# A graph convolution moved under the last step of the recurrence, with its banks cleared first in each tick

## The diff under test

Segments of `sweep` can now name the tick at which they begin, and the convolution begins at tick 69 (`CONV`) instead of 80, so that 11 of its ticks run beside the last step. Its stages use one bank each (6, 7 and 5), and so do the last step's transposes (4). VectorE's `add_self` and `to_x` and ScalarE's `keep_HT` and `scale_o`, which read those banks, come first in a tick. The adjacency is loaded into `edges`, group by group after the last aggregation that reads it. The first keys and queries of the attention use bank 4.

```diff
@@ -23,6 +23,7 @@
 VALUES_FROM = 5
 KQ = LOW + HEADS
 UNITS = NG * HEADS
+CONV = NG * (STEPS - 1) + 5
 
 ROW_K = 2 * GW
 TICKS = range(-HEADS - 1, UNITS + HEADS)
...
@@ -50,7 +51,8 @@
 def sweep(*segments, ring=2):
 
     n, spans, start = NG, [], 0
-    for blocks, stages in segments:
+    for blocks, stages, *begin in segments:
+        start = begin[0] if begin else start
         spans.append((start, start + int(blocks * n), stages))
         start += int(blocks * n)
     lead = max([0] + [o for _, _, stages in spans for o, _ in stages])
...
@@ -60,7 +62,7 @@
             for o, stage in stages:
                 t = i + o
                 if begin <= t < end:
-                    stage((t - begin) % n, t % ring, (t - begin) // n)
+                    stage((t - begin) % n, (t - begin) % ring, (t - begin) // n)
 
 
 def build(nc, x_in, adj_in, mask_in, w0_in, b0_in, a_in, ab_in, gw_in, wih_in, whh_in, bih_in, bhh_in,
...
@@ -261,6 +263,10 @@
             n = t - VALUES_FROM + HEADS
             return (n // HEADS, n % HEADS) if 0 <= n < UNITS else None
 
+        def kq_bank(g):
+
+            return 5 - g % 2 if g else 4
+
         @block.sync
         def _(sp):
             for g in range(2):
...
@@ -283,11 +289,10 @@
 
             sweep((1, [(4, by_pairs(load_x)), (2, load_adj)]), ring=4)
 
-            sp.wait_ge(c_glo, NG * (STEPS - 1) + 10)
-
             def load_adj2(g, b, _):
-                back(sp, d_T, g - 1)
-                sp.dma_start(adj4[:, b], adj_dram[:, g]).then_inc(d_ld[b], 16)
+                sp.wait_ge(c_g, NG * (STEPS - 2) + g + 1)
+                back(sp, d_ld[b], (g - b) * 8)
+                sp.dma_start(edges[:, g], adj_dram[:, g]).then_inc(d_ld[b], 16)
 
             sweep((1, [(0, load_adj2)]))
 
...
@@ -380,7 +385,7 @@
                 t = hT_all[:, g].rearrange("p (j e) -> p j e", e=P)
                 pool.tensor_tensor(t, t, bcast(b2row[:, :]), ALU.add).then_inc(d_t1, 1)
 
-            sweep((STEPS, [(0, h_minus_n)]), (1, [(-4, add_b2), (2, ln_pow(D_PH))]), (3 / NG, [(2, ln_pow(E_PH))]))
+            sweep((STEPS, [(0, h_minus_n)]), (1, [(-4, add_b2), (2, ln_pow(D_PH))], CONV), (3 / NG, [(2, ln_pow(E_PH))]))
             pool.wait_ge(d_HT, NG)
 
             def shift(u):
...
@@ -609,7 +614,7 @@
                 for j in range(GW):
                     o = g * GW + j
                     m = maskT[:, bass.ds(o, 1)]
-                    last = dve.scalar_tensor_tensor(x_all[:, g, j], ps[:, 4 + b, j * P:(j + 1) * P], m,
+                    last = dve.scalar_tensor_tensor(x_all[:, g, j], ps[:, 4, j * P:(j + 1) * P], m,
                                                     x_all[:, g, j], ALU.mult, ALU.add)
                 last.then_inc(c_x2, 1)
 
...
@@ -618,7 +623,7 @@
 
                 dve.wait_ge(d_T, g + 1)
                 back(dve, d_HT, g - 1)
-                dve.tensor_tensor(adjTd_s[:, b], ps[:, 6 + b].rearrange("p (j e) -> p j e", e=P), bcast(ident[:, :]),
+                dve.tensor_tensor(adjTd_s[:, b], ps[:, 6].rearrange("p (j e) -> p j e", e=P), bcast(ident[:, :]),
                                   ALU.add).then_inc(d_adjT, 1)
 
             def relu_add(g, b, _):
...
@@ -637,9 +642,10 @@
                 dve.tensor_tensor(MK[g].rearrange("p (j e) -> p j e", e=P), along(ident[:, 0:GW]),
                                   along(ident[:, GW:2 * GW]), ALU.add).then_inc(e_c, 1)
 
-            sweep((STEPS, [(1, split_h), (0, candidate), (-1, new_state), (1, low_g), (-3, to_x)]),
-                  (1, [(-3, constant_rows), (2, ln_stats(D_PH, lambda g, b: dve.wait_ge(c_x2, g + 1))), (-5, relu_add), (0, add_self),
-                       (1, ln_shift(D_PH, True))]),
+            sweep((1, [(0, add_self)], CONV),
+                  (STEPS, [(-3, to_x), (-1, new_state), (1, split_h), (0, candidate), (1, low_g)], 0),
+                  (1, [(-12, constant_rows), (2, ln_stats(D_PH, lambda g, b: dve.wait_ge(c_x2, g + 1))), (-5, relu_add),
+                       (1, ln_shift(D_PH, True))], CONV),
                   (3 / NG, [(2, ln_stats(E_PH, lambda g, b: dve.wait_ge(d_x3, g + 1))), (1, ln_shift(E_PH))]))
 
 
...
@@ -851,13 +857,13 @@
 
                 act.wait_ge(d_HT, g + 1)
                 back(act, d_o, g - 1)
-                act.activation(flat(HTd_s[:, b]), ps[:, 2 + b], ACT.Copy).then_inc(d_HTk, 1)
+                act.activation(flat(HTd_s[:, b]), ps[:, 7], ACT.Copy).then_inc(d_HTk, 1)
 
             def scale_o(g, b, _):
 
                 act.wait_ge(d_o, g + 1)
                 for j in range(GW):
-                    last = act.activation(hT_all[:, g, j * P:(j + 1) * P], ps[:, b, j * P:(j + 1) * P], ACT.Copy,
+                    last = act.activation(hT_all[:, g, j * P:(j + 1) * P], ps[:, 5, j * P:(j + 1) * P], ACT.Copy,
                                           scale=deg[:, g, j:j + 1])
                 last.then_inc(d_t, 1)
 
...
@@ -872,8 +878,9 @@
                 if graphs[-1] == GW - 1:
                     last.then_inc(ln_h, 1)
 
-            sweep((STEPS, [(1, high_h), (-2, keep_nat), (0, reset), (-3, keep_g), (1, high_g), (0, candidate_and_update)]),
-                  (1, [(-2, keep_HT), (0, ln_apply(D_PH, hd_s, lambda t: back(act, d_HT, t - NG * D_PH - 1), True)), (-3, scale_o)]),
+            sweep((1, [(-2, keep_HT), (-3, scale_o)], CONV),
+                  (STEPS, [(1, high_h), (-2, keep_nat), (0, reset), (-3, keep_g), (1, high_g), (0, candidate_and_update)], 0),
+                  (1, [(0, ln_apply(D_PH, hd_s, lambda t: back(act, d_HT, t - NG * D_PH - 1), True))], CONV),
                   (3 / NG, [(0, lambda g, b, _: apply_e(g, range(GW)))]))
 
 
...
@@ -1074,9 +1081,10 @@
                     back(pe, c_nat, t - 1)
                 else:
                     pe.wait_ge(c_nat, NG * (STEPS - 1))
-                    back(pe, c_x2, g - 1)
-                for j in range(GW):
-                    last = pe.transpose(ps[:, 4 + b, j * P:(j + 1) * P], hT_all[:, g, j * P:(j + 1) * P], ident[:, :])
+                    back(pe, c_x2, g)
+                bank = 4 + b if l < STEPS - 1 else 4
+                for j in range(GW):
+                    last = pe.transpose(ps[:, bank, j * P:(j + 1) * P], hT_all[:, g, j * P:(j + 1) * P], ident[:, :])
                 last.then_inc(c_T, 1)
 
             def step_trans(g, b, l):
...
@@ -1105,35 +1113,32 @@
             def d_trans(g, b, _):
 
                 pe.wait_ge(d_ld[b], (g - b) * 8 + 16)
-                back(pe, d_adjT, g - 1)
+                back(pe, d_adjT, g)
                 if isinstance(g, int) and g == 0:
                     pe.wait_ge(c_gk, NG * (STEPS - 1))
                 for j in range(GW):
-                    last = pe.transpose(ps[:, 6 + b, j * P:(j + 1) * P], adj4[:, b, j], ident[:, :])
+                    last = pe.transpose(ps[:, 6, j * P:(j + 1) * P], edges[:, g, j], ident[:, :])
                 last.then_inc(d_T, 1)
 
             def d_agg(g, b, _):
 
                 pe.wait_ge(d_adjT, g + 1)
                 pe.wait_ge(ln_h, NG * D_PH + g + 1)
-                back(pe, d_HTk, g - 1)
-                if isinstance(g, int) and g == 0:
-                    pe.wait_ge(c_t2, NG * STEPS)
-                    pe.wait_ge(c_sz, NG * STEPS)
-                for j in range(GW):
-                    last = pe.matmul(ps[:, 2 + b, j * P:(j + 1) * P], hd_s[:, b, j], adjTd_s[:, b, j], start=True, stop=True)
+                back(pe, d_HTk, g)
+                for j in range(GW):
+                    last = pe.matmul(ps[:, 7, j * P:(j + 1) * P], hd_s[:, b, j], adjTd_s[:, b, j], start=True, stop=True)
                 last.then_inc(d_HT, 1)
 
             def d_project(g, b, _):
 
                 pe.wait_ge(d_HTk, g + 1)
-                back(pe, d_t, g - 1)
-                for j in range(GW):
-                    last = pe.matmul(ps[:, b, j * P:(j + 1) * P], HTd_s[:, b, j], W2T[:, :], start=True, stop=True)
+                back(pe, d_t, g)
+                for j in range(GW):
+                    last = pe.matmul(ps[:, 5, j * P:(j + 1) * P], HTd_s[:, b, j], W2T[:, :], start=True, stop=True)
                 last.then_inc(d_o, 1)
 
             sweep((STEPS, [(0, gate_products), (-2, c_agg), (-2, last_trans), (-1, step_trans)]),
-                  (1, [(1, d_trans), (-1, d_agg), (-2, d_project)]))
+                  (1, [(-2, d_project), (-1, d_agg), (1, d_trans)], CONV))
 
 
             def logits(u):
...
@@ -1183,7 +1188,9 @@
 
             def transpose_he(g):
 
-                bank = 5 - g % 2
+                bank = kq_bank(g)
+                if g == 1:
+                    pe.wait_ge(e_kqlo, 1)
                 pe.wait_ge(ln_h, NG * E_PH + g + 1)
                 back(pe, e_o, g - 2)
                 for j in range(GW):
```

(10 more changed lines are left out.)

## What the kernel has to compute

```python
h = relu(layernorm(x)); x = x + attention_by_exp(h, adj)          # A
h = relu(layernorm(x))                                            # B, C
for l in range(5):
    m = einsum('bnd,de->bne', h, weight[l])
    agg = einsum('bij,bid->bjd', adj != 0, m)
    h = gru_cell(agg, h, w_ih, w_hh, b_ih, b_hh)
x = x + h * nodemask[..., None]
h = relu(layernorm(x))                                            # D
adj_hat = adj + eye; d = sum(adj_hat, -1) ** -0.5
x = x + relu((d[:, :, None] * adj_hat * d[:, None, :]) @ h @ W.T + b)
h = relu(layernorm(x)); x = x + multi_head_attention(h, adj)      # E
```

## Baseline

| | us |
|---|---|
| median of 3 runs | 999.33 |
| profiled execution, its own time | 999.65 |
| its span | 997.8 |
| TensorE (PE) busy | 904.1 (91%) |
| ScalarE (ACT) busy | 782.5 (78%) |
| VectorE (DVE) busy | 749.1 (75%) |
| GpSimd (POOL) busy | 654.1 (66%) |

### Its profile

How to read it: one execution, slowest core, us unless ns; L and a number is a source line. 1 busy time by engine, 2 the same in 40 slices (tenths; PEclk the granted TensorE clock), 3 DMA queues, 4 the chain that set the end, 5 groups by cost and what they waited for, 6 DMA issues and landing times.

```text
span 997.8 us, 18638 instructions
## 1 busy us (share of the span) xinstructions
PE 904.1 (91%) x5433; PEld 768.0 (77%) x5433; DVE 749.1 (75%) x2717; ACT 782.5 (78%) x1581; POOL 654.1 (66%) x560
## 2 busy tenths in 40 slices
PE   4777689999999999999999878499999999999997
PEld 3667568888888888888888677377777788777896
DVE  4798866666666666666689999488888788888885
ACT  3799787777777777777766579499989898898996
POOL 2477535655555656565666657388878888888896
PEclk9999999999999999999999979799999999999999
DMA  7240000000000000000000022000000100000000
GB/s 201 69 131 25 1 1 1 1 1 1 1 1 1 2 1 1 1 1 1 1 1 22 22 68 82 14 14 25 26 26 25 46 26 25 25 25 26 26 25 22
DMA packets 48139, 25.36 MB, mean 25 GB/s; under 512 B 2852, under 2 KB 47607, under 8 KB 48039
## 3 DMA queue, kind: packets, MB, share of 16 engines
q1 hardware_dynamic: 46768, 23.44, 8.3%
q10 hardware_dynamic: 1078, 0.53, 0.2%
q0 software_dynamic: 192, 0.20, 0.1%
HBM read 18.92 MB, written 4.19 MB: 23 GB/s over the span
## 4 chain that ended last, share of the span: by engine, by line
PE 46%; POOL 24%; ACT 10%; DVE 9%; issue 9%; SPq 1%; DMA 1%; POOLq 0%; DVEq 0%; ACTq 0%
POOL edges L396 11%; PE ps L1047 11%; PE ps L1049 11%; PE ps L1048 11%; POOL gT_all L389 6%; PE ps L1100 6%; POOL edges L389 5%; ACT work L733 3%; PE ps L1079 3%; DVE bn L426 2%; ACT hT_all L860 1%; ACT work L779 1%; POOL work L403 1%; DMA hT_all<-in_L_gnn_fc_w 1%; PE ps L1169 1%
## 5 line engine op out<-in xcount | busy, mean ns | idle before, releaser
L371 POOL TENSOR_TENSOR work<-hT_all,work 128x512 f32<-128x512 f32 x80 | 120.6, 1508 | 181.4 <-ACT work L825 181.4
L1047 PE MATMUL ps<-split,gru_w 128*128 128x512 f32 x480 | 197.4, 411 | 1.4 <-DVE split L574 1.4
L1049 PE MATMUL ps<-split,gru_w 128*128 128x512 f32 x480 | 190.1, 396 | 0.0
L1048 PE MATMUL ps<-split,gru_w 128*128 128x512 f32 x480 | 190.0, 396 | 0.0
L1169 PE MATMUL ps<-hT_all,edges 128*128 128x128 f32 x1024 | 141.1, 281 | 11.4 <-ACT edges L895 11.3
L1169 PEld LDWEIGHTS ps<-hT_all,edges 128*128 128x128 f32 x1024 | 125.4, 191 | 22.7 <-ACT edges L895 20.2
L396 POOL TENSOR_TENSOR edges<-edges,small 128x512 f32<-128x512 f32 x128 | 134.4, 1050 | 10.8 <-DVE small L654 10.8
L375 POOL TENSOR_TENSOR work<-work 128x512 f32<-128x512 f32 x80 | 129.1, 1614 | 6.3
L597 DVE SCALAR_TENSOR_TENSOR work<-ps,gate_b,work 128x512 f32<-128x512 f32 x80 | 60.0, 751 | 78.7 <-ACT work L817 78.5
L349 POOL TENSOR_TENSOR rstd<-ve,half 128x4 f32<-128x4 f32 x64 | 66.4, 1038 | 78.7 <-DVE ve L436 59.9
L649 DVE TENSOR_REDUCE small<-edges 128x4 f32<-128x512 f32 x128 | 86.8, 678 | 41.3 <-ACT edges L889 41.0
(11 more groups left out here) (166 smaller groups left out, 2275.5 us busy)
## 6 DMA issues: line engine op xcount, KB each, us to landing
gT_all<-in_adj SPq DMA_DIRECT2D x32, 256.0 KB, 2.9
x_all<-in_x SPq DMA_DIRECT2D x16, 256.0 KB, 3.3
work<-in_adj SPq DMA_DIRECT2D x16, 256.0 KB, 2.8
out_x<-x_all SPq DMA_DIRECT2D x16, 256.0 KB, 2.6
gru_w<-split SPq DMA_DIRECT2D x64, 4.0 KB
gru_w<-gru_w SPq DMA_DIRECT2D x64, 4.0 KB
hT_all<-in_L_gnn_fp_w ACTq DMA_DIRECT2D x1, 512.0 KB, 8.2
hT_all<-in_L_gnn_fc_w SPq DMA_DIRECT2D x1, 512.0 KB, 8.3
```

The lines of the kernel that those rows point to most:

```text
L371: pool.tensor_tensor(flat(diff[:, b]), hT_all[:, g], flat(cand_n[:, b]), ALU.subtract).then_inc(c_d, 1)
L1047: pe.matmul(ps[:, bank], hi, split[:, b, src], start=start, stop=False)
L1048: pe.matmul(ps[:, bank], lo, split[:, b, src], start=False, stop=False)
L1049: return pe.matmul(ps[:, bank], hi, split[:, b, src + 1], start=False, stop=stop)
```

## Forecast, written ahead of the run

VectorE was taken to bound the merged tick, 7.46 us against 7.65 us unmerged. Eleven such ticks gain 2.1 us and the entry another microsecond or so, giving 996.0 us, between 989 and 1003.

## On the chip

Slower: a run takes 6.7% more time than it did.

The changed kernel takes 1067.18 us (median of 4 runs, 1066.13 to 1067.94) against 999.89 us of the kernel before in the same session: a ratio of 1.0674, 95% interval 1.0656 to 1.0693. That is 67 us slower, where 996 us were forecast.

The account below looks back on a forecast made before the run.

Parts of the forecast that it names:

- counter-case: Merged ticks: both chains lock as VectorE clears two banks and finishes old state first; 8.2 us tick, 1005 us; slower: 0.24.
- The size of the merged tick: Last step plus convolution on VectorE: 7.09 us of work, 7.46 us a tick with VectorE 95% busy.
- What the merge saves: Eleven merged ticks against 7.65 us per unmerged pair: 6 us at best, 2.1 us expected.
- The entry: Start of the convolution: TensorE enters warm instead of waiting at granted clock 0.69, gaining another microsecond or so.

## Looking back

### Why the prediction was wrong

The forecast was 996 us, 3 us faster. The measured time is 1067.2 us against 999.9, a ratio of 1.067.

**The main cause: the order of VectorE's stages, in the 67 ticks of the recurrence ahead of the merge.** The change put the new state (the last step of a group's update) ahead of the candidate (the first VectorE step of the next group's update) on VectorE. In data the candidate of a group doesn't need the new state of the group before. But VectorE works off its stream in order, so the candidate now waits for the new state, which waits for GpSimd's multiplication, which waits for ScalarE's tanh, which waits for the candidate of the group before. This ring takes 6.22 us where TensorE's tick took 5.54 us. The trace gives 48.1 us over these 67 ticks, 0.72 each, and shows VectorE idle for 2.94 us before each new state. With that one stage put back in the changed kernel the 67 ticks took what they took before, and the time was 1015.3 us, 52 us less. With that one stage moved in the kernel before, and nothing merged, they took 47.8 us more. That this kernel's time, 1067.3 us, equals that of the whole change is chance: 17.6 us of it arise in its unmerged last step.

**The prediction's scope missed it.** It said that the change deletes no arithmetic and puts 11 ticks of the convolution on top of the last step, and it priced those 11 ticks alone. The line that reorders VectorE's recurrence stages acts on all 80 ticks, and the prediction gave the 67 ahead of the merge no term: it put at nothing what measured 48 us. Its counter-case did name the mechanism, that VectorE must finish the old state before it reaches the candidate, but for the eleven merged ticks alone. There the order cost nothing: from tick 67 to the last residual addition the changed kernel took 139.7 us, and just as much with the stage put back.

**The size of the merged tick was wrong.** It was forecast at 7.46 us, from VectorE's busy shares of both stages added up (7.09 us) with 5% idle. Measured were 7.66 to 7.75 us in early ticks and 9.3 to 9.4 us in late ones. That VectorE bounds them was right: it is 96 to 97% busy there, with TensorE at 80 to 83%. The work was sized rightly too: with the stage put back, a late tick of 9.33 us less its two waits of 1.0 and 1.1 us is 7.2 us. But the sum took VectorE's times from stretches where it seldom met GpSimd. Merged, its 128 x 4 operations fall under GpSimd's 128 x 512 ones and last until those end: 1.2 us in place of 0.15. In the changed kernel the two small operations of the convolution took 11.1 + 14.3 = 25.4 us in all, in the kernel before 2.9 + 2.6 = 5.5 us. Such a wait counts as busy time, so the busy share hides it. With GpSimd's bias addition cut to 4 columns, the late tick of the merged kernel fell by 1.08 us and the kernel by 6.5 us, while the same cut in the unmerged kernel changed nothing.

The Trainium skill, page "SBUF — State Buffer", section "SBUF: two separate sides", calls the port pair that VectorE and GpSimd share an exclusive lock, held for a whole instruction; VectorE contends for it with operations in a two-port mode, and with those on two SBUF inputs when GpSimd's operation reads SBUF. The trace agrees: the operation on two 128 x 4 SBUF operands ends at 628.71 us, when GpSimd's multiplication ends at 628.69. Operations that read PSUM keep their length: in the kernel with single banks and no overlap, the addition out of PSUM at 606.05 us took 0.69 us beside GpSimd's bias addition from 606.07 to 607.34.

**What the merge saves was too large.** Eleven unmerged ticks at 3.01 us would be 33 us; measured, the stretch behind the last candidate shrank by 26.5 us, from 67.0 to 40.5. Just behind the recurrence two ticks took 6.67 and 6.40 us, where the corresponding two had taken 3.4 us each: TensorE's transposes of the last step wait for VectorE to clear their single bank, and VectorE waits for TensorE in turn. Read from the trace, these 6.3 us are as much as the missing 6; no run tries them by themselves. Without any overlap the single banks and the new order cost 13 us by another ring, with 3.84 us a tick of the convolution, and the kernel took 1013.0 us.

**The entry did not get better.** The prediction counted on another microsecond because TensorE would enter the convolution with its clock granted. The pause moved instead of going away: in the changed kernel TensorE waited 5.85 us just behind the last candidate, and the granted clock was 0.50 from 667 to 672 us. The four transposes there took 1.09 us, against 0.63 us at full clock.

**The way to the other side** was a merged tick of 8.2 us and 1005 us, because VectorE must clear two banks and finish the old state ahead of the candidate. The mean of the eleven merged ticks, 8.45 us with the order put back, is close to it, but not by that mechanism: VectorE waited there neither for TensorE nor for the new state's input. The closeness is luck. Merging two stages in which VectorE is over 90% busy had little to win from the start.

The Trainium skill, page "Perfetto Trace Analysis", section "Optimization Strategy", says that interleaving may help where the most contended engine changes over time. By busy shares it changes here: TensorE shows 10.00 us of 10 in the last step, ScalarE 10.00 in the convolution. But VectorE is busy for 9.28 and 9.24 us of 10 in the two, and the interleaving cost 16 us.

**The sum, as measured.** The order costs 48 us by the trace (52 us between the medians of 1067.2 and 1015.3). The merge costs 16 us net. What it loses to the waits of VectorE's small operations for GpSimd is, in the kernel with the order put back, about 1.0 us in each of eleven merged ticks beside GpSimd's multiplication, and 1.1 us more in each of the late five or six, some 17 us; without them the merge would be about even, which is an estimate from this sum. The smaller part, beside the bias addition, was shown by the cut to be worth 6.5 us; the larger part, beside the multiplication, was read from the trace and not tried by itself. Another 4.4 us of the profiled time lie ahead of the recurrence and have no known cause.

### What to carry to other kernels

When a diff reorders the stages of an in-order engine, write down the ring that the new order closes: follow one group from the moved stage through every engine back to the same place, add up the durations, and compare with the present tick. A stage that is free where another engine has a whole tick for its part can cost a fixed toll on every tick when it is put ahead of work that feeds that engine.

Before two stages are merged, add up the busy time of every engine over both, not only of the engine that paces each. If one comes out nearly full, there is little to win. If that one is VectorE, also add up GpSimd's time, and look for tiny VectorE operations whose length is that of a GpSimd instruction: such a wait is booked as busy time.

### What the runs showed of the hardware that was not expected

A VectorE operation on 128 x 4 elements with two SBUF operands took 0.15 us alone and 1.25 us when it was issued while a GpSimd operation on 128 x 512 was running. The same holds for one with a single SBUF operand (the addition of epsilon, 0.17 us against 1.18 us, in the merged kernel with the order put back). In the other direction, GpSimd's two operations of the recurrence took 1.51 and 1.61 us on average in the kernel before and 1.30 and 1.32 us in the changed one, where the ring keeps VectorE idle while they run; that gain was worth nothing, since they had become part of the ring.
